# Two-layer graph network on one core: the stage between the layers is done block by block inside the first layer's walk

## The chip, the cores and the metric

One core of a Trainium2 chip. The time is the device time of one launch in microseconds (us), median over runs. An engine is named as in the profile: PE (TensorE), PEld (its weight loads), DVE (VectorE), ACT (ScalarE), POOL (GpSimd), SP (SyncE, used for DMA queues only).

## The reference

12500 nodes with 128 features, 400000 edges sorted by destination.

```python
h = relu(layernorm(x))
x = x + (segment_sum(edge_weight[:, None] * h[src], dst) @ W.T + b)      # layer 0
h = relu(layernorm(x))
# layer 1, per edge: up = h @ W_up (scaled); silu MLP of edge_attr_8 -> weights;
# up[src] times edge_attr_4 and weights -> 256 message values; segment_sum over dst; @ W_out
x = x + layer1(h, edge_attr_4, edge_attr_8)
```

## The kernel before, in words

Features of all nodes lie in SBUF in `arena`, 98 blocks of 128 nodes. First the normalised rows are written to a table in HBM (`h0_table`), staged in the second half of `agg`. Each layer is then a *walk* over the edges: 625 items of 5 tiles of 128 edges. Five items are a body (`BODY`, 125 of them), five bodies a macro (`CH`, 25 of them), for which 125 tiles of edge data are loaded and transposed at once (`load_edges`, `turn`, `copy_turned`; a "prep").

For each tile POOL issues one indirect DMA that gathers 128 rows of 512 B from the layer's table into one of 25 slots of `rows` (L364). PE multiplies the gathered rows with a one-hot matrix (`hot`, made by DVE: destination minus the item's `base`, 64 columns wide) and DVE adds the 64 sums of an item to `agg` at the item's base (`add_sums`). ACT turns source indices into `picks` for the item five places on. POOL may run 25 slots ahead: before it fills the slots of an item it waits for the picks and for the item five places back to be used (`L.used`). Destinations are sorted, so the bases rise through the nodes.

Between the walks stands the middle stage, 14 groups of 7 blocks (`GB`, `NBG`): ACT copies the sums out of `agg`, PE multiplies with W and adds the bias (`linear`), DVE adds x and takes row statistics (`add_x`, `row_stats`, `row_scales`), ACT normalises (`norm_step`), PE transposes (`turn_rows`), DVE copies, PE multiplies with the layer-1 weights (`table_rows`), ACT copies, and SP stores x and the new rows to `x1_table` and `up_table`. POOL clears `agg` behind it. When all is stored (`table_ready`), SP loads layer 1's first edge data, nine DMAs; PE and ACT run six rounds of transposition (`turn` r=0 to 5; r=2 to 5 for the MLP's inputs) and the MLP for the first item, and the second walk starts. At the end 14 groups are multiplied with `w_out` and stored.

Each engine runs its program in order; `after(eng, turn, semaphore, value)` is a wait followed by an increment of a semaphore of the engine's own. Some fallback of several passes exists (`passes`), with these inputs there is one pass.

The tables behind the one-hot matrices: `base_i`, `base_neg` (one partition, 651 values) are written by `make_plan`; the first one stands ahead of the walk, and each pass ends with another.

Of the kernel before, what the change touches and what calls it, by code (L numbers as in the profile page):

```python
# [6 lines left out]
P = 128  # L7
G = 5
W = 64
BODY = 5  # L10
SLOTS = G * BODY
CH = 5
# [13 lines left out]
def build_gnn(nc, x, src, dst, ea4, ea8, ew, W0, b, Wus, Wuv, A1, b1, A2, b2, A3, Wos, Wov, out):  # L26

    f32, i32, bf16 = mybir.dt.float32, mybir.dt.int32, mybir.dt.bfloat16  # L30
# [22 lines left out]
    PREPS = M + 1  # L53

# [4 lines left out]
    with ExitStack() as ctx:  # L59
# [7 lines left out]
        agg = sb("agg", [P, 2 * NODES])  # L67
# [19 lines left out]
        base_neg = sb("base_neg", [1, NIT + 26])  # L87
        small = sb("small", [P, 4])
# [42 lines left out]
        spare = lambda i: agg[:, NODES + i * GW:NODES + (i + 1) * GW]  # L131
        sums_st, h_st, h_turn, up_st = (spare(i) for i in range(4))
# [13 lines left out]
        b_mlp, b_turn = bank[6], bank[7]  # L146

# [21 lines left out]
        sums_in = sem("sums_in")  # L169
        lin_ready = sem("lin_ready"); x1_ready = sem("x1_ready"); x1_stored = sem("x1_stored")  # L170
        h_turned = sem("h_turned"); h_copied = sem("h_copied")
        up_ready = sem("up_ready"); up_out = sem("up_out"); up_stored = sem("up_stored"); up_saved = sem("up_saved")
# [3 lines left out]
        class Layer:  # L176

            def __init__(self, n):
# [3 lines left out]
                self.loads = (3, 3 + 2 * PAIRS)[n]  # L182
                self.table = (h0_table, up_table)[n]
                self.plan = s("plan")
                self.plan_step = s("plan_step")
                self.meta_in = s("meta_in")
                self.floats = s("floats")
# [56 lines left out]
        def _(sp):  # L244
# [14 lines left out]
            def load_edges(L, prep, macro):  # L259

                after(sp, sp_turn, L.turned, L.rounds * prep + 1)
                for to, of in edge_data[L.n]:
                    sp.dma_start(to, tiles(of)[ds(MT * macro, MT), :]).then_inc(L.meta_in, 16)
                if L.n == 1:
                    items = ea8.rearrange("(i t b e) c -> i t b (e c)", b=16, e=8, t=G)
                    for q in range(PAIRS):
                        for k in range(2):
                            sp.dma_start(raw_ef[q:q + PAIRS * (IM - 1) + 1:PAIRS, :, k, :],
                                         items[ds(IM * macro, IM), min(2 * q + k, G - 1), :, :]).then_inc(L.meta_in, 16)

            def load_all_edges(L):
# [6 lines left out]
                after(sp, sp_turn, L.meta_in, 16 * L.loads * (L.preps_before(passes) + 1))  # L278
# [15 lines left out]
            load_all_edges(layers[0])  # L294

            sp.sem_inc(up_saved, 1)
            with sp.Fori(0, NBG) as t:
                sp.wait_ge(x1_ready, t + 2)
                sp.dma_start(rows_of(x1_table, t), cut(arena[:, ds(t * GW, GW)])).then_inc(x1_stored, 16)
                sp.wait_ge(up_out, t + 2)  # L300
                sp.dma_start(rows_of(up_table, t), cut(up_st)).then_inc(up_stored, 16)
                after(sp, up_saved, up_stored, 16 * t + 16)
            sp.wait_ge(x1_stored, 16 * NBG)
            sp.sem_inc(table_ready, 1)
            sp.sem_inc(layers[1].turned, 1)
            load_edges(layers[1], 0, 0)
# [25 lines left out]
        def _(pool):  # L332
# [6 lines left out]
            nc.gpsimd.memset(agg[:, 0:NODES], 0.0).then_inc(agg_zeroed, 1)  # L339
# [3 lines left out]
            for L in layers:  # L343
                pool.sem_inc(L.used, (G, 2 * G)[L.n])
                if L.n == 1:
# [695 lines left out]
```

## Time and profile before

| | |
|---|---|
| median of 3 runs | 8232.62 us (8232.42 to 8233.53) |
| the profiled execution | 8235.03 us, span 8233.3 us |
| POOL busy | 5941.4 us, 72% |
| PE busy | 5217.8 us, 63% |
| DVE busy | 3654.6 us, 44% |
| ACT busy | 2991.5 us, 36% |
| mean granted PE clock | 0.973 of full |

The span is the time from the first to the last instruction on the core. Shares are averages over stages with different limits, so the stages are looked at one by one.

### The profile page before, as it was taken

To read this page: it belongs to the slowest core of one execution; us is meant where nothing else is said; L and a number is where in the kernel's file an instruction comes from. 1 tells how busy PE (TensorE), PEld (TensorE's weight loads), DVE (VectorE), ACT (ScalarE), POOL (GpSimd) and SP (SyncE) were. 2 spreads that over 40 slices of the span, in tenths; PEclk is the share of its full clock that TensorE was granted. 3 is DMA by queue.
4 is the path that set the end of the run, shared out by engine and by line. 5 is a ranking of instruction groups with operands and counts; after the bars stand their busy time and mean duration, and the time that the engine had idled before them with its cause. 6 is when DMAs were issued, how large, how long until landed. Compare 5 with 4: busy or idle time off the path is not lost.

```text
span 8233.3 us, 137632 instructions
## 1 busy us (share of the span) xinstructions
PE 5217.8 (63%) x28267; PEld 4503.8 (55%) x28267; DVE 3654.6 (44%) x11935; ACT 2991.5 (36%) x9290; POOL 5941.4 (72%) x6273
## 2 busy tenths in 40 slices
PE   2433343343343343343678888888888888888887
PEld 2333333333333333333567777777777777777776
DVE  3222222222222222222346666666666666666664
ACT  2000000000000000000247676676676667667665
POOL 5777777777777777777337777777777777777773
PEclk9999999999999999999879999999999999999999
DMA  4222222222222222222122222222222222222223
GB/s 106 54 54 53 53 54 53 53 54 53 54 54 54 53 54 54 53 54 53 49 72 57 57 62 57 57 62 57 57 62 57 57 62 57 57 61 58 57 58 94
DMA packets 358741, 482.72 MB, mean 59 GB/s; under 512 B 171005, under 2 KB 252561, under 8 KB 358592
## 3 DMA queue, kind: packets, MB, share of 16 engines
q0 software_dynamic: 200000, 410.00, 19.0%
q1 hardware_dynamic: 157044, 70.83, 3.2%
q10 hardware_dynamic: 1676, 1.67, 0.1%
q8 instruction: 6, 0.10, 0.0%
q14 instruction: 15, 0.12, 0.0%
HBM read 456.42 MB, written 25.67 MB: 59 GB/s over the span
## 4 chain that ended last, share of the span: by engine, by line
POOL 43%; issue 30%; PE 14%; ACT 6%; DMA 2%; POOLq 2%; ACTq 2%; DVE 1%; SPq 0%; DVEq 0%
POOL rows L364 43%; PE bank L930 4%; ACT arena L373 3%; PE bank L868 3%; PE bank L879 2%; PE bank L862 2%; DMA rows<-up_table,picks 2%; ACT arena L447 1%; POOLq L218 1%; PE bank L843 1%; PE bank L855 1%; ACTq L373 1%; DMA out_dram<-arena 1%; ACT agg L392 1%; PE bank L969 0%
## 5 line engine op out<-in xcount | busy, mean ns | idle before, releaser
L364 POOL DMA_INDIRECT rows<-h_table,picks x3125 | 2956.0, 946 | 1020.7 <-issue 951.9
L364 POOL DMA_INDIRECT rows<-up_table,picks x3125 | 2953.4, 945 | 1002.5 <-issue 930.1
L918 PE MATMUL bank<-hot,rows 128*128 128x64 f32 x6250 | 1482.7, 424 | 2371.8 <-DMA rows<-h_table,picks 2371.8
L918 PEld LDWEIGHTS bank<-hot,rows 128*128 128x128 f32 x6250 | 1379.8, 329 | 2477.3 <-issue 1972.5
L373 ACT ACTIVATE arena<-rows,arena 128x128 f32<-128x128 f32 x6250 | 1784.9, 362 | 51.4 <-issue 18.4
L930 PEld LDWEIGHTS bank<-hot,scratch 128*128 128x128 f32 x12500 | 1624.2, 198 | 318.5 <-DVE scratch L722 187.0
L373 ACT ACTIVATE picks<-src_t 128x5 int32 (+1 forms) x1260 | 260.4, 207 | 4216.7 <-DMA rows<-h_table,picks 3649.8
L930 PE MATMUL bank<-hot,scratch 128*128 128x64 f32 x12500 | 1607.6, 277 | 118.4 <-DVE scratch L722 118.4
L668 DVE TENSOR_TENSOR agg<-bank,agg 128x64 f32 x626 | 140.6, 225 | 2852.0 <-PE bank L918 2851.2
L879 PE MATMUL bank<-a_pair,scratch 128*128 128x256 f32 (+1 forms) x3756 | 984.3, 372 | 0.0
L708 DVE TENSOR_REDUCE arena<-arena 128x64 f32<-128x192 f32 x1250 | 535.0, 428 | 804.4 <-ACT arena L373 789.8
L697 DVE TENSOR_TENSOR arena<-rows,bank 128x128 f32<-128x128 f32 x2500 | 681.9, 314 | 349.0 <-DMA rows<-up_table,picks 342.9
L686 DVE TENSOR_SCALAR hot<-iota_free,dst_t,w_edge 128x64 f32<-128x64 f32 x3125 | 757.5, 327 | 131.0 <-issue 78.2
L719 DVE TENSOR_TENSOR scratch<-arena,bank 128x384 f32<-128x384 f32 x1250 | 804.6, 644 | 1.0 <-PE bank L879 1.0
L862 PE MATMUL bank<-arena,a_blocks 128*128 (+1 forms) x2016 | 552.2, 397 | 208.5 <-ACT scratch L456 203.3
L879 PEld LDWEIGHTS bank<-a_pair,scratch 128*128 128x128 f32 x3756 | 639.4, 198 | 36.4 <-issue 0.6
L868 PE MATMUL bank<-arena,a_pair 128*128 (+1 forms) x1254 | 564.6, 533 | 133.5 <-ACT arena L447 114.5
L447 ACT ACTIVATE arena<-bank,b_col 128x480 f32 (+1 forms) x504 | 556.9, 1105 | 181.0 <-PE bank L862 178.3
L862 PEld LDWEIGHTS bank<-arena,a_blocks 128*128 128x128 f32 x2016 | 360.6, 199 | 281.8 <-issue 129.4
L722 DVE TENSOR_TENSOR scratch<-arena,bank 128x128 f32<-128x128 f32 x1250 | 391.1, 313 | 0.0
L868 PEld LDWEIGHTS bank<-arena,a_pair 128*128 128x128 f32 x1254 | 204.2, 193 | 332.2 <-issue 318.6
L456 ACT ACTIVATE scratch<-bank,b_col 128x384 f32<-128x384 f32 x627 | 355.1, 566 | 51.9 <-PE bank L868 45.4
(95 smaller groups left out, 1921.3 us busy)
## 6 DMA issues: line engine op xcount, KB each, us to landing
rows<-h_table,picks POOLq DMA_INDIRECT x3125, 2.5
rows<-up_table,picks POOLq DMA_INDIRECT x3125
arena<-in_edge_attr_dram SPq DMA_DIRECT2D x162, 100.0 KB
arena<-in_edge_attr_dram SPq DMA_DIRECT2D x27, 250.0 KB
h_table<-agg SPq DMA_DIRECT2D x14, 448.0 KB, 6.1
x_table<-arena SPq DMA_DIRECT2D x14, 448.0 KB, 3.0
up_table<-agg SPq DMA_DIRECT2D x14, 448.0 KB, 3.0
arena<-x_table SPq DMA_DIRECT2D x14, 448.0 KB, 3.9
```

The costliest lines, as they stand in the source:

```text
L364: pool.indirect_dma_start(out=rows[:, s, :], out_offset=None, in_=L.table[:, :], in_offset=bass.IndirectOffsetOnAxis(ap=picks[:, s:s + 1], ...
L373: return nc.scalar.activation(to, of, ACT.Copy, **k)
L447: nc.scalar.activation(hid1[:, ds((n % 2) * BODY * PAIRS, BODY * PAIRS), :].rearrange("p q (b e) -> p e b q", e=NE8) [:, 2 * r:2 * r + 2], ...
L686: last = v.tensor_scalar(hot[:, THIRD[j], t, :], iota_free[:, :], dst_t[:, ds(col + t, 1)], w_edge[:, ds(col + t, 1)], ALU.is_equal, ALU.mult)
L697: last = v.tensor_tensor(scaled[g][:, :, :, 5 + i, :].rearrange("p c k u -> p k c u"), rows[:, G * j + a:G * j + z, :].rearrange("p k (c u ...
L708: v.tensor_reduce(scaled[g][:, 0, :, 4, :], scaled[g][:, 1, :, 5:8, :].rearrange("p k i u -> p k u i"), axis=AX.X, op=ALU.add).then_inc(L. ...
L719: v.tensor_tensor(msg[g][:, :, 1:4, :], four[:, :, 1:4, :], wts[:, 0].unsqueeze(2).to_broadcast([P, 2 * (z - a), 3, MUL]), ALU.mult)
L862: last = mm(b_mlp[:, 16 * BODY * PAIRS * i:16 * BODY * PAIRS * (i + 1)], a1_blocks[:, 2 * r + i, :], ef_t[:, :, ds((n % (2 * CH)) * BODY * ...
L868: mm(b_mlp[:, 0:PAIRS * P].rearrange("p (q e) -> p q e", q=PAIRS), a2_pair[:, :], hid1[:, ds((n % 2) * BODY * PAIRS + PAIRS * j, PAIRS), : ...
L879: last = mm(to[:, :, 64 * (2 * q - a):64 * (2 * q - a + k)], hid2[:, THIRD[j], q, :], a3_pair[:, :].rearrange("p (h x) -> p h x", h=2)[:, ...
L918: last = mm(b_sums[j][:, 0:W], rows[:, G * j + t, :], hot[:, third, t, :], start=t == 0, stop=t == G - 1)
L930: last = mm(b_sums[j][:, W * half:W * (half + 1)], msg[g][:, 2 * k + half, :, :].rearrange("p c u -> p (c u)"), hot[:, third, a + k, :], s ...
```

## The change

The middle stage is cut into single blocks, and each becomes a *step* that ACT, PE and DVE run within the first walk, at items 0, 2 and 4 of each body (`STEPS`): the block of 128 nodes that lies below the current base goes through the linear map, normalisation and product, and SP stores it to both tables. There are 375 such steps for 96 blocks, so a block is usually done several times with the same result; the last two blocks are done after the walk. `agg` is cleared by DVE, 128 columns a step, behind the block. Which block is next stands in a new table `block_i`, made by `make_blocks` ahead of the walk and read into a register by ACT, DVE and SP. In a step PE first transposes the rows that the step before has normalised, and then does the linear map.

Further: the second half of `agg` is cleared by DVE ahead of the first walk, once the first table is stored; the plan, the casts and the block table stand behind this clear; the loads of the MLP's inputs have a semaphore of their own (`ef_in`), so that layer 1's first three loads are issued before the second table stands; `w_out` is put together by DVE at the end of layer 1; the plan at the end of each pass is gone; DVE's `hot` is made one item ahead, after the sums are added.

```diff
+    STEPS = (0, 2, 4)
+    NST = len(STEPS)
+    LAST = NB - 2
...
+        agg_all = sb("agg", [P, P + 2 * NODES])
+        agg = agg_all[:, P:P + 2 * NODES]
+        sums_st, x1_st, h_st, h_turn, up_st = (scratch[:, P * i:P * (i + 1)] for i in range(5))
+        b_lin, b_turned, b_up = (bank[i][:, 0:P] for i in range(3))
...
 SP
+            def store_x1(t, at):
+                after(sp, sp_turn, x1_out, t + 1)
+                sp.dma_start(x1_table[ds(at, P), :], x1_st).then_inc(x1_stored, 16)
+            def store_up(t, at):
+                after(sp, sp_turn, up_out, t + 1)
+                sp.dma_start(up_table[ds(at, P), :], up_st).then_inc(up_stored, 16)
+            def store_body(p, m, c):
+                n = m * CH + c
+                for q, j in enumerate(STEPS):
+                    t = (p * NBODY + n) * NST + q
+                    item = n * BODY + j
+                    block_at = lambda i: sp.value_load(block_i[0:1, ds(i, 1)], min_val=0, max_val=NODES - 2 * P)
+                    store_x1(t, block_at(item + 1))
+                    store_up(t, block_at(item if q == 0 else item - 1))
...
+            load_edges(layers[1], 0, 0, feats=False)
+            store_x1(done, LAST * P)
+            store_up(done, sp.value_load(block_i[0:1, NIT:NIT + 1], min_val=0, max_val=NODES - 2 * P))
+            store_x1(done + 1, (LAST + 1) * P)
+            store_up(done + 1, LAST * P)
+            store_up(done + 2, (LAST + 1) * P)
+            after(sp, sp_turn, x1_stored, 16 * (done + 2))
+            after(sp, sp_turn, up_stored, 16 * (done + 3))
             sp.sem_inc(table_ready, 1)
+            load_edges(layers[1], 0, 0, ends=False)
...
 POOL
-                    pool.wait_ge(layers[0].walked, 1)
-                    nc.gpsimd.memset(agg[:, NODES + 4 * GW:2 * NODES], 0.0).then_inc(agg_zeroed, 1)
-                    with pool.Fori(0, NBG) as t:
-                        after(pool, pool_turn, lin_ready, NH * t + 2 * NH)
-                        nc.gpsimd.tensor_copy(agg[:, ds(t * GW, GW)].rearrange("p (b n) -> p b n", n=P),
-                                              zeros[:, :].unsqueeze(1).to_broadcast([P, GB, P])).then_inc(agg_zeroed, 1)
-                    pool.wait_ge(table_ready, 2)
...
 ACT
+            def up_rows(t):
+                after(act, act_turn, up_done, t + 1)
+                after(act, act_turn, up_stored, 16 * t)
+                copy(up_st, b_up, scale=INV_UP).then_inc(up_out, 1)
+            def step(t, at):
+                after(act, act_turn, lin_done, t)
+                copy(sums_st, agg[:, ds(at, P)]).then_inc(st_in, 1)
+                up_rows(t)
+                after(act, act_turn, st_var, t + 1)
+                nc.scalar.activation(deviations[:, 0:1], spread[:, 0:1], ACT.Sqrt).then_inc(st_sd, 1)
+                after(act, act_turn, st_scales, t + 1)
+                nc.scalar.activation(h_st, x1_st, ACT.Relu, bias=scales[:, 1, 0:1], scale=scales[:, 0, 0:1]
+                                     ).then_inc(st_normed, 1)
...
+                        after(act, act_turn, L.blocks, p + 1)
                     copy_turned(L, p, 0, 0)
...
+                            if L.n == 0 and j in STEPS:
+                                seq = n * BODY + j
+                                after(act, act_turn, L.added, p * (NIT + 1) + seq + 2)
+                                at = act.value_load(block_i[0:1, ds(seq + 1, 1)], min_val=0, max_val=NODES - 2 * P)
+                                step((p * NBODY + n) * NST + STEPS.index(j), at)
...
 DVE
+            def make_blocks(L, p):
+                def then(ins, k):
+                    ins.then_inc(L.plan_step, 1)
+                    dve.wait_ge(L.plan_step, 6 * p + k)
...
+                now = base_neg[:, 0:NIT + 1]
+                then(v.tensor_scalar(block_i[:, :], now, -1.0 / P, None, ALU.mult), 1)
+                then(v.tensor_scalar(block_f[:, :], block_i[:, :], float(P), None, ALU.mult), 2)
+                then(v.tensor_tensor(block_i[:, :], block_f[:, :], now, ALU.add), 3)
+                then(v.tensor_scalar(block_i[:, :], block_i[:, :], 0.0, float(P), ALU.is_gt, ALU.mult), 4)
+                then(v.tensor_tensor(block_f[:, :], block_f[:, :], block_i[:, :], ALU.subtract), 5)
+                then(v.tensor_scalar(block_i[:, :], block_f[:, :], float(-P), 0.0, ALU.add, ALU.max), 6)
+                dve.sem_inc(L.blocks, 1)
...
+            def copy_turned_rows(t):
+                dve.wait_ge(st_turned, t + 1)
+                dve.wait_ge(up_done, t)
+                v.tensor_copy(h_turn, b_turned).then_inc(h_copied, 1)
+            def step(t, at):
+                copy_turned_rows(t)
+                dve.wait_ge(lin_done, t + 1)
+                dve.wait_ge(x1_stored, 16 * t)
+                dve.wait_ge(st_normed, t)
+                v.tensor_tensor(x1_st, b_lin, arena[:, ds(at, P)], ALU.add).then_inc(x1_out, 1)
+                if not isinstance(at, int):
+                    v.tensor_copy(agg_all[:, ds(at, P)], zeros[:, :])
+                dve.wait_ge(x1_out, t + 1)
+                v.bn_stats(stats[:, 0, :], x1_st).then_inc(st_stats, 1)
...
+                v.bn_aggr(moments[:, 0, :], stats[:, 0, :]).then_inc(st_stats, 1)
...
+                v.tensor_scalar(spread[:, 0:1], moments[:, 0, 1:2], EPS, None, ALU.add).then_inc(st_var, 1)
+                dve.wait_ge(st_sd, t + 1)
+                v.reciprocal(scales[:, 0, 0:1], deviations[:, 0:1]).then_inc(st_inv, 1)
...
+                v.scalar_tensor_tensor(out=scales[:, 1, 0:1], ...).then_inc(st_scales, 1)
...
+                    if L.n == 0:
+                        add_sums(L, p, seq, j)
...
+                        make_hot(p, seq + 1, n + (j + 1) // BODY, (j + 1) % BODY)
+                        if j in STEPS:
+                            at = dve.value_load(block_i[0:1, ds(seq + 1, 1)], min_val=0, max_val=NODES - 2 * P)
+                            step((p * NBODY + n) * NST + STEPS.index(j), at)
+                        continue
...
+                if L.n == 0:
+                    dve.wait_ge(table_ready, 1)
+                    v.memset(agg[:, NODES:2 * NODES], 0.0)
                 with dve.Fori(0, passes) as p:
+                    make_plan(L, p)
                     floats(L, p, 0)
+                    next_plan(L, p)
+                    if L.n == 0:
+                        make_blocks(L, p)
...
+                    done = passes * NBODY * NST
+                    step(done, LAST * P)
+                    step(done + 1, (LAST + 1) * P)
+                    copy_turned_rows(done + 2)
...
 PE
+                if r == 2:
+                    after(pe, pe_turn, L.ef_in, 16 * 2 * PAIRS * (prep + 1))
...
+            def turn_rows(t):
+                after(pe, pe_turn, st_normed, t)
+                pe.wait_ge(h_copied, t)
+                nc.tensor.transpose(b_turned, h_st, ident[:, :]).then_inc(st_turned, 1)
+            def linear(t):
+                pe.wait_ge(x1_out, t)
+                pe.wait_ge(st_in, t + 1)
+                mm(b_lin, sums_st, w_t[:, :], start=True, stop=False)
+                mm(b_lin, ones[0:1, :], bias_row[0:1, :], start=False, stop=True).then_inc(lin_done, 1)
+            def table_rows(t):
+                pe.wait_ge(up_out, t)
+                pe.wait_ge(h_copied, t + 1)
+                mm(b_up, h_turn, w_up[:, :], start=True, stop=True).then_inc(up_done, 1)
...
                                 last.then_inc(L.sums, 1)
                                 if first and j == 0:
                                     turn(L, p, m + 1, 0)
+                                if j in STEPS:
+                                    t = (p * NBODY + n) * NST + STEPS.index(j)
+                                    turn_rows(t)
+                                    linear(t)
+                                    table_rows(t)
```

## Rows read from the trace of the kernel before

**Rows 1.** Stretches: us, then busy us (instructions) per engine, PE clock, DMA share, GB/s

```profile
1000.00:2000.00 1000.00, 396.27 (x1656) 366.17 (x1656) 232.06 (x967) 37.45 (x181) 756.48 (x800) 1.00 0.20 54
...
3985.00:4210.00 225.00, 183.51 (x712) 142.28 (x711) 81.87 (x311) 68.01 (x169) 23.61 (x19) 0.74 0.22 63
```

**Rows 2.** Groups of the first walk, 165 to 3985 us: busy, mean ns, idle before

```profile
L364 POOL DMA_INDIRECT rows<-h_table,picks x3055 | 2889.7, 946 | 930.9 <-issue 930.9
...
L686 DVE TENSOR_SCALAR hot<-iota_free,dst_t,w_edge 128x64 f32<-128x64 f32 x3055 | 740.6, 327 | 128.0 <-issue 76.4
```

**Rows 3.** Waits of POOL from 4200 us on: us in total, times, longest

```profile
POOL rows L364 <- DVE scratch L722: 34.0, 70, 5.9
```

**Rows 4.** Timeline, POOL's first and last gather of the first walk

```profile
80.93 1.14 POOL L364 DMA_INDIRECT rows<-h_table,picks  x1 [68.83 <-ACT picks L373]
...
3987.91 0.94 POOL L364 DMA_INDIRECT rows<-h_table,picks  x1 [0.30 <-issue]
```

**Rows 5.** Timeline at 2011 us, a gather beside DVE's one-hot matrices

```profile
2011.24 1.20 DVE L686 TENSOR_SCALAR hot<-iota_free,dst_t,w_edge 128x64 f32<-128x64 f32 x5
2011.84 0.97 POOL L364 DMA_INDIRECT rows<-h_table,picks  x1 [0.30 <-issue]
```

**Rows 6.** The first table's stores: duration min/median/max, first and last start; landing times

```profile
L288 SPq DMA_DIRECT2D h_table<-agg x14: 424/1557/1645, 55.1 to 73.2; - x14
...
DMA to landing us min/median/max: 2.5/3.2/6.3
```

**Rows 7.** Timeline of DVE and ACT at the start of the first walk

```profile
74.34 0.54 DVE L645 TENSOR_SCALAR base_neg<-base_f,flag 1x651 f32<-1x651 f32 x1
...
75.67 0.29 DVE L660 CAST ends_f<-raw_ends 125x256 f32<-125x256 int32 x1 [0.60 <-issue]
...
78.86 0.28 ACT L373 ACTIVATE src_t<-bank 128x125 f32<-128x125 f32 x1 [14.04 <-PE bank L855]
...
88.47 0.23 DVE L668 TENSOR_TENSOR agg<-bank,agg 128x64 f32 x1 [0.82 <-issue]
```

**Rows 8.** Timeline of the end of the first walk and the middle's start

```profile
3993.11 0.22 DVE L668 TENSOR_TENSOR agg<-bank,agg 128x64 f32 x1 [5.97 <-PE bank L918]
...
3994.91 7.57 POOL L348 MEMSET agg<- 128x8960 f32 x1 [6.06 <-DVEq L766]
...
3995.13 7.38 DVE L773 COPY w_out<-raw_w_out 32x32 f32<-32x32 f32 x1 [0.59 <-DVE flag L648]
```

**Rows 9.** Timeline of the middle: one linear block and one group's normalisation; a clear

```profile
4003.23 0.80 PE L969 MATMUL bank<-w_t,agg 128*128 128x128 f32 x2 [10.35 <-DVE w_out L777]
...
4004.68 0.80 PE L969 MATMUL bank<-w_t,agg 128*128 128x128 f32 x2
...
4014.77 1.45 DVE L589 BATCH_NORM_STATS2 stats<-arena 128x6 f32<-128x128 f32 x7
...
4018.26 2.80 ACT L392 ACTIVATE agg<-arena,scales 128x128 f32<-128x128 f32 x7 [0.63 <-DVE scales L604]
...
4195.74 3.04 DVE L746 MEMSET agg<- 128x3584 f32 x1 [0.74 <-issue]
```

**Rows 10.** Chain that ended last, crossing to layer 1: start us, us, what

```profile
4191.51 2.98 DMA up_table<-agg
...
4204.04 4.10 DMA arena<-in_edge_attr_dram
...
4216.42 1.97 PE bank L843 x8
```

**Rows 11.** Timeline of POOL: first gather of layer 1, and the 26th

```profile
4214.82 0.98 POOL L364 DMA_INDIRECT rows<-up_table,picks  x1 [37.84 <-ACT picks L373]
...
4248.90 0.94 POOL L364 DMA_INDIRECT rows<-up_table,picks  x1 [3.11 <-DVE scratch L722]
```

**Rows 12.** Timeline of the second walk's end

```profile
8141.46 0.29 DVE L673 TENSOR_TENSOR agg<-bank,agg 128x128 f32 x1 [1.84 <-PE bank L930]
...
8143.47 1.79 ACT L373 ACTIVATE rows<-agg 128x1024 f32 x2 [3.38 <-DVEq L766]
```

More of the change, by code:

```diff
@@ L277, in load_all_edges @@
                     load_edges(L, L.preps_before(p) + PREPS, 0)
-                after(sp, sp_turn, L.meta_in, 16 * L.loads * (L.preps_before(passes) + 1))
+                after(sp, sp_turn, L.meta_in, 16 * 3 * (L.preps_before(passes) + 1))
+                if L.n == 1:
+                    after(sp, sp_turn, L.ef_in, 16 * 2 * PAIRS * (L.preps_before(passes) + 1))
             sp.sem_inc(layers[0].turned, 1)
@@ new lines, in _ @@
+            with sp.Fori(0, passes) as p:
+                load_edges(L, L.preps_before(p) + 1, 1)
+                after(sp, sp_turn, L.blocks, p + 1)
+                with sp.Fori(0, M - 2) as m:
+                    store_body(p, m, 0)
+                    load_edges(L, L.preps_before(p) + m + 2, m + 2)
+                    with sp.Fori(1, CH) as c:
+                        store_body(p, m, c)
+                for m in (M - 2, M - 1):
+                    store_body(p, m, 0)
+                    load_edges(L, L.preps_before(p) + m + 2, 0)
+                    with sp.Fori(1, CH) as c:
+                        store_body(p, m, c)
@@ L801, in _ @@
-                    with dve.Fori(0, NBG - 1) as t:
-                        add_x(t + 1)
-                        row_stats(t + 1, NBG + t + 1, 0)
-                        copy_turned_rows(t)
-                        dve.wait_ge(normed, NBG + t + 1)
-                        row_scales(NBG + t + 1, 0)
-                    copy_turned_rows(NBG - 1)
+                    done = passes * NBODY * NST
+                    step(done, LAST * P)
+                    step(done + 1, (LAST + 1) * P)
+                    copy_turned_rows(done + 2)
@@ new lines, in _ @@
+                    after(dve, dve_turn, h_copied, done + 3)
+                    v.memset(agg[:, (LAST - 2) * P:NODES], 0.0)
+                    v.tensor_copy(b_iota, iota_free[:, :])
+            dve.wait_ge(w_in, 16 * len(loads))
+            v.tensor_copy(w_out[0:MUL, 0, 0:MUL], raw_w_out[0:MUL, 0:MUL])
+            v.tensor_scalar(w_out[0:MUL, 1, 0:MUL], raw_w_out[0:MUL, MUL:2 * MUL], INV_R3, None, ALU.mult)
+            for i in range(3):
+                lo = MUL * (i + 1)
+                last = v.tensor_copy(w_out[lo:lo + MUL, :, MUL + i:MUL + i + 3 * MUL - 2:3],
+                                     raw_w_out[lo:lo + MUL, 0:2 * MUL].rearrange("p (k w) -> p k w", k=2))
@@ L810, in _ @@
+            last.then_inc(w_set, 1)
             dve.sem_inc(fin_out, NH)
@@ L993, in _ @@
-                    pe.wait_ge(w_set, 1)
-                    linear(0)
-                    linear(1)
-                    with pe.Fori(0, NBG - 2) as t:
-                        turn_rows(t)
-                        linear(t + 2)
-                        table_rows(t)
-                    for t in (NBG - 2, NBG - 1):
-                        turn_rows(t)
-                        table_rows(t)
+                    done = passes * NBODY * NST
+                    for t in range(2):
+                        turn_rows(done + t)
+                        linear(done + t)
+                        table_rows(done + t)
```

212 lines of the change are left out of this document (66 added, 146 removed).

## The prediction, made before the changed kernel was run

> **What bounds the kernel now.** I read the stretches first, then the groups and waits of the walks, then the timelines where the stages meet. In the first walk POOL is busy 756 of 1000 us, PE 396, DVE 232, ACT 37 [rows 1]. POOL's remaining quarter is not waiting for anybody: of the 930.9 us that it is idle ahead of its gathers, 930.9 are its own issue time [rows 2]. One gather takes 946 + 305 ns; from the first to the last it is (3987.91 - 80.93) / 3124 = 1.2506 us each [rows 4], so an item of five takes 6.25 us and a body 31.3 us. The walk's length is 3125 gathers, whatever the other engines do in their three quarters of idle time, as long as they keep up. The second walk has the same pace; there POOL waits only 34.0 us in all for DVE's products, most of it at its start [rows 3].
>
> Between the walks POOL gathers nothing. It stops at 3987.91 [rows 4] and begins again at 4214.82, and after 25 gathers it stalls until 4248.90 because the first item's MLP isn't through [rows 11]. This is where time can be won: in 3985 to 4210 us POOL is busy for 23.6 of 225 us, with clears [rows 1].
>
> **The change part by part.** I measure everything in the time at which POOL's gathers start, as these set the end.
>
> *Ahead of the first walk.* Before, ACT's first copy of source indices is at 78.86 [rows 7] and the first gather 2.07 us later [rows 4]. Now DVE waits for the first table: the last store is issued at 73.2 for some 1.6 us and lands about 3.2 us later, so it stands at 78.0 [rows 6]. Then DVE clears 12544 columns; the row is 3.04 us for 3584 [rows 9], so 10.6 us, to 88.6. Two plan tables at 0.54 each to 89.7, cast and its gap 1.1 us [rows 7], a small add 0.2, then the six dependent passes of make_blocks over 626 values on one partition. The nearest row has 0.54 [rows 7]; two of the six have two tensor inputs and will be slower, and each hands over to the next: I take 3.9 (bounds 3.2 and 4.8). ACT waits for them, so its copy comes at 95.0 instead of 78.9: **+16** (14 to 20). Nothing hides this, since every gather needs picks. PE's four transpositions run beside make_blocks and are done first (cast at 90.9, and 75.67 to 78.86 is 3.2 us [rows 7]).
>
> *The steps in the walk.* One step, in dependent order: ACT reads its register (DVE's reading costs up to 0.82 [rows 7]) and copies 128 columns, 0.45 with handover (seven in 2.80 [rows 9]); PE's linear block 1.45 (4003.23 to 4004.68 [rows 9]); DVE's add about 0.35; statistics of one block 0.28 (seven in 1.45 [rows 9]) plus a handover of 0.15; the small operations up to the start of ACT's Relu: 4014.77 to 4018.26 less the 1.45 is 2.04 us for seven blocks, of which the aggregation of the other six goes, so about 1.3; Relu 0.5. From ACT's copy to Relu's end: 0.45 + 1.5 + 0.35 + 0.43 + 1.3 + 0.5 = 4.5 us. With add_sums, two register loads and the wait for the item, the chain on DVE holds it for some 6 to 7 us. All that DVE does in a body is then 3 x 6.5 + 2 x 2.3 (an item without a step: load 0.8, add 0.25, five one-hots 1.2) = 24 us against 31.3 of POOL. PE: its items take 2.4 each, the step adds a transposition, the linear block and a product, 0.72 + 1.45 + 0.72, so 5 x 2.4 + 3 x 2.9 = 21 us. POOL is covered further by its 25 slots: an item's use may be late by four items, 25 us. SP has two register loads and two issues a step, in 10 us; each 64 KB store must land before the next step writes its buffer, and a 448 KB store lands in 2.98 [rows 10]. The stores add 48 MB to a walk whose DMA share is 0.20 [rows 1]. All this costs nothing while the cover stands; without it, every us by which a body exceeds 31.3 costs 125 us. For collisions with the gathers I add **+2** (0 to 16).
>
> *The crossing.* The last gather lies at T (3987.91 before) and its item's sums are added at T + 5.2 [rows 4, 8]. Now the last item has a step: transposition and linear block 2.2, add, statistics and small operations 2.1, then the last add_sums with its register load 1.1: T + 10.6. Two steps more at 4.5: T + 19.6. Transposition 0.75, copy 0.35, product 0.8, copy 0.45, store 2.98 [rows 10]: the second table stands at T + 25 (18 to 35). Before it stood at 4191.51 + 2.98 = 4194.49 [rows 10], T + 206.6. **-181.6**. In it goes also DVE's 7.38 us for w_out, which stood on the path because it began beside POOL's clear of 7.57 us [rows 8].
>
> *Layer 1's start.* Which wait ends last here? The picks no longer wait for the MLP's inputs, so the first gather comes some 4 us after the table instead of 4214.82 - 4194.49 = 20.3 [rows 10, 11]. But POOL fills 25 slots and then needs the first item mixed, and this needs the MLP's inputs, which are still loaded after the table. Before they landed at 4204.04 + 4.10 = 4208.14, 13.65 after the table; three loads ahead of them go, 1.1 us: 12.5. From the first round that turns them to the 26th gather it was 4216.42 to 4248.90 = 32.5 [rows 10, 11]. So the 26th gather comes at 12.5 + 0.1 + 32.5 = 45.1 after the table instead of 54.4: **-9.3** (-5 to -17), and not the 16 us of the first gather. POOL's stall grows from 3 to about 10 us.
>
> *The end.* DVE's last plan goes (from 8141.75, the end of the add, to ACT's copy at 8143.47 are 1.7 us [rows 12]): -1.2. w_out is now put together here, but with POOL idle its small copies need about 1 us beside ACT's copy of 1.79 [rows 12], so nothing.
>
> **Sum.** 16 + 2 - 181.6 - 9.3 - 1.2 = -174.1; 8233.3 - 174.1 = 8059.2 us of span. The profiled execution took 8235.03, the median of the runs is 8232.62, 0.7 less than the span. So **8059**, 2.1% faster. Adding up the terms' bounds and leaving out the unlikeliest corners gives 8043 to 8085 for this case.
>
> **A rule that speaks against it.** DVE's clear in a step is a copy from SBUF to SBUF, new in the walk and beside POOL's gathers, 375 times. A bound from rows: the clear of 128 columns is at least 3.04 x 128 / 3584 = 0.11, and with the fixed part of a small operation 0.17 to 0.3 us. What rows show: beside DVE's five one-hot operations a gather took 0.97 instead of 0.94 [rows 5], and with 3055 of them in the walk the mean is 946 [rows 2]. POOL and DVE can lock each other out, though: a copy of 32x32 took 7.38 us beside POOL's clear [rows 8]. The Trainium skill (SBUF — State Buffer, "SBUF: two separate sides") has that rule: the port pair that DVE and GpSimd share is an exclusive lock, an fp32 SBUF-to-SBUF copy takes it, and a DMA issued by GpSimd then can't write its descriptors. Rows 8 agree with the lock; rows 5 don't show a gather held for an operation's length, but a one-hot isn't a plain copy.
>
> **Rivals.** (a) *The clear holds up POOL*: each of 375 clears delays a gather by its whole length, 0.17 to 0.3 us: +64 to +113 in place of +2, 8121 to 8170. For it: rows 8. Against it: rows 5, and that POOL has a gap of 0.30 us between gathers into which a clear of 0.17 that has waited for the gather's end fits. (b) *The steps overrun the gathers* (the slower side): the steps are a serial chain over three engines with some ten handovers; if DVE's step takes S, a body takes 3 S + 4.6, which passes 31.3 at S = 8.9 and eats the whole gain of 174 us (1.4 us a body) at S = 9.4. At S = 10.5, 36.1 x 125 adds 600 us: 8660. For it: each register load and wait is priced from a kernel where the engines sit idle. Against it: 24 of 31.3 us by the rows, and steps at items 4 and 0 alone are neighbours. (c) *The start costs less and layer 1's start gains more*: the table stands early enough, or the MLP's rounds run faster than before, as PE's granted clock in the middle was 0.74 [rows 1]: up to -22 more, 8037. (d) *Nothing changes*: the middle's time goes into the walk one to one; that is (b) at exactly S = 9.4, and very unlikely to hit.
>
> **How the numbers follow.** Forecast 0.74, (a) 0.11, (b) 0.05, (c) 0.09, (d) 0.01. Forecast and (c) together are 0.83; with their bounds the range is 8036 to 8100. Within 0.2% (16 us, about what a measurement of this kernel tells from no change) only (d), 0.01; slower (b), 0.05; faster 0.94.
>
> **What the new profile would show.** POOL's first gather at 97 and a DVE clear of 10.6 us ahead of it; a mean of 946 ns and only issue idle through the walk, the last gather at 4004 to 4006; the second table at most 35 us later; first gather of layer 1 soon after it, then a stall of about 10 us ahead of the 26th. Wrong would be: POOL waiting for PE's matrices or ACT's picks inside the first walk (b), gathers longer than 0.95 beside the clears (a), a step's chain on DVE near 9 us.

## The result and the profile after

The changed kernel takes 8050.78 us (median of 4 runs, 8050.48 to 8051.19) against 8232.52: ratio 0.978, interval 0.9763 to 0.9797, 181.7 us less. Predicted were 8059 us and a range of 8036 to 8100. The profiled execution has a span of 8048.8 us and took 8050.52.

Stretches of the changed kernel; columns as in [rows 1]:

```profile
1000.00:2000.00 1000.00, 605.69 (x2328) 515.02 (x2328) 388.75 (x1733) 153.37 (x565) 756.41 (x800) 1.00 0.25 66
...
3985.00:4050.00 65.00, 35.97 (x131) 29.20 (x130) 17.15 (x76) 11.55 (x40) 27.54 (x30) 1.00 0.21 56
```

The steps are in the walk: PE's busy time rose from 396 to 606 of 1000 us, DVE's from 232 to 389, ACT's from 37 to 153, and POOL's stayed at 756. The gap between the walks is gone as a stretch.

POOL's gathers in the first walk (200 to 3900 us; busy, mean ns, idle before), and its waits from 4010 us on, answering to [rows 2, 3]:

```profile
L403 POOL DMA_INDIRECT rows<-h_table,picks x2960 | 2798.7, 946 | 902.0 <-issue 902.0
```

```profile
POOL rows L403 <- issue: 920.0, 3019, 0.3
POOL rows L403 <- DVE scratch L812: 41.9, 88, 6.7
POOL rows L403 <- ACT picks L412: 34.1, 18, 28.9
```

A gather still takes 946 ns, and all of POOL's idle time in the walk is its own issue. Timeline of POOL: the first gathers of both walks, the last of the first walk, and the 26th of the second [rows 4, 11]; DVE's clear ahead of the first; and on the chain that ended last the second table's last store and the last load of the MLP's inputs [rows 10]:

```profile
81.98 10.51 DVE L837 MEMSET agg<- 128x12544 f32 x1 [6.10 <-issue]
...
99.62 1.14 POOL L403 DMA_INDIRECT rows<-h_table,picks  x1 [87.44 <-ACT picks L412]
...
4005.53 0.94 POOL L403 DMA_INDIRECT rows<-h_table,picks  x1 [0.30 <-issue]
...
4035.41 0.94 POOL L403 DMA_INDIRECT rows<-up_table,picks  x1 [28.93 <-ACT picks L412]
...
4072.04 0.94 POOL L403 DMA_INDIRECT rows<-up_table,picks  x1 [5.74 <-DVE scratch L812]
```

```profile
4027.40 1.54 DMA up_table<-scratch
...
4034.87 4.41 DMA arena<-in_edge_attr_dram
...
4039.42 1.98 PE bank L912 x8
```

From these the time can be told stage by stage, each from one start of a gather to another. The last gather of all starts at 8131.90 before and at 7950.40 after.

| stage | before | after | difference | predicted |
|---|---|---|---|---|
| to the first gather | 80.93 | 99.62 | +18.7 | +16 |
| first walk (first to last gather) | 3906.98 | 3905.91 | -1.1 | +2 |
| last gather to second table | 206.58 | 23.41 | -183.2 | -181.6 |
| second table to 26th gather | 54.41 | 43.10 | -11.3 | -9.3 |
| 26th to last gather | 3883.00 | 3878.36 | -4.6 | 0 |
| last gather to the end | 101.40 | 98.40 | -3.0 | -1.2 |
| sum | 8233.3 | 8048.8 | -184.5 | -174.1 |

### The profile page after: what moved, and what is told of

Read it like the earlier page. It is cut to its first block, busy times and chain, and to the rows that moved or that the text cites. A ratio compares the mean times of both kernels' runs of the same rounds, so it can differ in the third digit from the quotient of the medians.

```text
span 8048.8 us, 162972 instructions
## 1 busy us (share of the span) xinstructions
PE 5880.6 (73%) x30223; PEld 4965.9 (62%) x30223; DVE 4201.8 (52%) x14666; ACT 3379.7 (42%) x10632; POOL 5915.3 (73%) x6258
## 4 chain that ended last, share of the span: by engine, by line
POOL 43%; issue 29%; PE 15%; ACT 5%; DMA 2%; POOLq 2%; ACTq 2%; DVE 1%; DVEq 0%; SPq 0%; PEldq 0%
POOL rows L403 43%; PE bank L1021 5%; PE bank L937 3%; ACT arena L412 3%; PE bank L948 3%; PE bank L931 2%; DMA rows<-up_table,picks 1%; POOLq L228 1%; ACT arena L486 1%; PE bank L912 1%; PE bank L924 1%; ACTq L412 1%; DMA out_dram<-arena 1%; ACT agg L431 0%; DVE scratch L812 0%
## 5 line engine op out<-in xcount | busy, mean ns | idle before, releaser
L735 DVE TENSOR_SCALAR hot<-iota_free,dst_t,w_edge 128x64 f32<-128x64 f32 x3130 | 774.0, 337 | 116.0 <-issue 75.2
L742 DVE COPY scratch<-bank 128x128 f32<-128x128 f32 x378 | 110.2, 291 | 1064.2 <-PE bank L955 1023.8
L412 ACT ACTIVATE scratch<-bank 128x128 f32<-128x128 f32 x378 | 104.9, 278 | 1157.2 <-PE bank L966 1157.2
```

What stands on the lines that cost most here:

```text
L412: return nc.scalar.activation(to, of, ACT.Copy, **k)
L735: last = v.tensor_scalar(hot[:, THIRD[j], t, :], iota_free[:, :], dst_t[:, ds(col + t, 1)], w_edge[:, ds(col + t, 1)], ALU.is_equal, ALU.mult)
```

## Experiments

The time of one and the same kernel wanders, and the wander has a plain form: in some executions a gather of the first walk takes 945 to 946 ns in the mean, in others 947 to 948, so that 6250 of them differ by up to 19 us. Where an effect is smaller than that, stages of the profiled executions are compared instead of whole times. The table at the end of this section has both.

**The changed kernel again**, run beside three others, as a measure of that wander.

> The changed kernel once more, beside the next three on the same chip, since a gather's mean time has been seen at 944 to 947 ns from one execution to the next, which alone moves 6250 gathers by up to 19 us. Every theory: within 20 us of 8055, and the stages other than the two walks as in its first profile, within 1 us.

Median 8050.85, but one run at 8066.67, and the profiled one has a span of 8064.9 with gathers of 948 ns. Its walks are 3912.8 and 3885.5 (26th to last) instead of 3905.9 and 3878.4; the stages between them are 23.5 and 43.0. So the rows "first walk" and "26th to last gather" of the table above show nothing of the change: 1.1 and 4.6 us are less than what two executions of one kernel differ by.

**DVE's clear behind the first one-hot matrices** (the plan, cast and block table no longer wait for the first table):

```diff
-                    dve.wait_ge(table_ready, 1)
-                    v.memset(agg[:, NODES:2 * NODES], 0.0)
...
                         make_hot(p, 0, 0, 0)
+                        dve.wait_ge(table_ready, 1)
+                        v.memset(agg[:, NODES:2 * NODES], 0.0)
```

> DVE's clear of the second half of agg (10.5 us) and its wait for the first table stand behind the first one-hot matrices instead of ahead of the plan. My theory (the start is a serial chain table, clear, plan, blocks, picks): the first gather comes when the table stands, at about 82 instead of 99.6 us, the clear runs beside the first gathers and costs nothing, because 25 slots cover it: 8034 us against 8050.8. Rival (the clear locks POOL out of the shared port): the gathers beside it wait up to 10.5 us, 8044 us. Rival (the clear's time was hidden anyway): 8051 us.

Median 8058.79, but the kernel before took longer beside it as well (median 8243.83, where it was 8232.52 beside the changed kernel), so the profiled executions are compared: span 8040.8, 8.0 less than the changed kernel's, with gathers of 945 ns here and 946 there. The first gather comes at 83.31. Timeline of DVE and POOL in this kernel:

```profile
84.75 0.94 POOL L403 DMA_INDIRECT rows<-h_table,picks  x1 [0.30 <-issue]
85.74 10.51 DVE L844 MEMSET agg<- 128x12544 f32 x1 [2.56 <-DMA raw_w<-in_edge_weight_dram]
86.00 11.22 POOL L403 DMA_INDIRECT rows<-h_table,picks  x1 [0.30 <-issue]
...
97.52 0.94 POOL L403 DMA_INDIRECT rows<-h_table,picks  x1 [0.30 <-issue]
```

My theory of the start held: without the clear on the chain the first gather is 16.3 us sooner. My theory of the cover fell, and the rival was right: the third gather began 0.26 us after the memset and ended 0.97 us after the memset's end, so it got its work done only when DVE was through, and the walk grew by 9.5 us, to 3915.4.

**The clear in 98 memsets of 128 columns**, in the same place:

```diff
+                        for b in range(NB):
+                            v.memset(agg[:, NODES + b * P:NODES + (b + 1) * P], 0.0)
```

> As clear_late, but the clear of 12544 columns beside the first gathers is 98 memsets of 128 columns. In clear_late one gather took 11.2 us beside the one memset of 10.5. Theory (DVE's operation holds the port pair until it ends, and POOL's gather takes it in between): with short operations the gathers go on; none over 1.5 us, the walk back at about 3906 us, and about 16 us less than the changed kernel. Rival (POOL gets nothing as long as DVE has clears queued): one gather of 11 us or more again, as in clear_late, some 8 us less. Rival (the memsets take longer in parts, 0.17 us each are 16 us, and the first items come late for the 25 slots): POOL waits for matrices in its first 50 us.

Median 8033.36, 17.5 less than the changed kernel run beside it (8050.85). Timeline of DVE and POOL:

```profile
83.27 13.81 DVE L845 MEMSET agg<- 128x128 f32 x98
83.42 1.14 POOL L403 DMA_INDIRECT rows<-h_table,picks  x1 [71.23 <-ACT picks L412]
84.86 0.95 POOL L403 DMA_INDIRECT rows<-h_table,picks  x1 [0.30 <-issue]
...
96.11 0.94 POOL L403 DMA_INDIRECT rows<-h_table,picks  x1 [0.30 <-issue]
```

DVE is busy with clears without a break for 13.8 us, and the gathers go on every 1.25 us. The expected total held; that DVE's queue of clears keeps POOL out is refuted. The same columns, cleared in one operation, held a gather for that operation's length, and cleared in short ones held none. Each short memset takes 0.165 us, at whatever point of a gather it begins, so neither engine is seen to wait for the other here; whether the long one differs from them in more than its length is not shown.

**The clear on ACT:**

```diff
+                    if L.n == 0:
+                        act.wait_ge(table_ready, 1)
+                        act.wait_ge(agg_zeroed, 1)
+                        copy(agg[:, NODES:2 * NODES].rearrange("p (b n) -> p b n", n=P),
+                             zeros[:, :].unsqueeze(1).to_broadcast([P, NB, P])).then_inc(agg_zeroed, 1)
```

> As clear_late, but ACT makes the clear, one copy of a repeated zero block to 12544 columns, behind the first picks. Theory (only DVE and POOL share a port pair): no gather over 1.2 us, ACT is away for 10 to 11 us, which 25 slots cover; first gather at 83, walk 3906 us, 16 us less than the changed kernel. Rival (any write of that length to SBUF holds up the gathers): one gather of 11 us as in clear_late. Rival (ACT's picks come too late): POOL waits for picks behind its 25th gather.

Median 8033.90. Timeline of ACT and POOL:

```profile
83.28 10.64 ACT L412 ACTIVATE agg<-zeros 128x12544 f32<-128x12544 f32 x1
84.11 1.14 POOL L403 DMA_INDIRECT rows<-h_table,picks  x1 [71.93 <-ACT picks L412]
85.55 0.94 POOL L403 DMA_INDIRECT rows<-h_table,picks  x1 [0.30 <-issue]
...
94.29 0.94 POOL L403 DMA_INDIRECT rows<-h_table,picks  x1 [0.30 <-ACT picks L412]
```

A single operation of 10.64 us on ACT holds up no gather, so it isn't the writing of 12544 columns as such. The picks came in time. The median is 17 us less than that of the changed kernel run beside it.

**Three more copies in every step**, to columns that nobody reads:

```diff
+                    for k in range(3):
+                        v.tensor_copy(scratch[:, 1024 + k * P:1152 + k * P], zeros[:, :])
                     v.tensor_copy(agg_all[:, ds(at, P)], zeros[:, :])
```

> Each step in the walk makes three more SBUF-to-SBUF copies of 128x128 on DVE, to a part of SBUF that nobody reads, ahead of its clear. Measured for the present copy: 0.31 us each. Theory (POOL is not held up, DVE has time to spare): the walk's gathers stay at 1.250 us, 8051 us, within 4. Rival (each copy delays a gather by its length): 375 x 3 x 0.2 to 0.3 us, 8276 to 8388 us. Rival (DVE's step is close to POOL's pace and gets 0.6 to 0.9 us longer): 3 x 7.1 + 2 x 2.1 = 25.5 us a body against 31.3, still 8051.

Median 8063.92 (8047.60 to 8065.96; the spread is that of the gathers), span 8045.8. POOL's gathers from 200 to 3900 us in this kernel:

```profile
L403 POOL DMA_INDIRECT rows<-h_table,picks x2961 | 2798.3, 945 | 902.3 <-issue 888.9 <-PE bank L1006 6.7 <-ACT picks L412 6.7
```

There are 1125 more SBUF-to-SBUF copies, and a gather takes 945 ns in the mean; the first walk is 3904.5. The waits for PE and ACT in it are pieces of the usual 0.3 us of issue under another name, as the idle total of 902.3 shows. The rival that asks for 225 us or more is refuted. Why do short copies cost POOL nothing? The changed kernel's own trace shows who waits. Timeline of DVE's clear in a step, once ahead of a gather and once 0.63 us into one:

```profile
2000.12 0.22 DVE L752 COPY agg<-zeros 128x128 f32 x1
2000.19 0.96 POOL L403 DMA_INDIRECT rows<-h_table,picks  x1 [0.30 <-issue]
...
2011.44 0.95 POOL L403 DMA_INDIRECT rows<-h_table,picks  x1 [0.30 <-issue]
...
2012.07 0.36 DVE L752 COPY agg<-zeros 128x128 f32 x1
```

The second copy ends 0.99 us after its gather's start. So do all of this kind: of the 355 clears between 200 and 3900 us, the 191 that begin 0.53 to 0.72 us into a gather end 0.99 to 1.00 us after its start and take 0.28 to 0.46 us for it; the other 164 take 0.21 to 0.29, and no gather there is over 1.00. The waiting is on DVE's side, and DVE has time to spare.

**A step at all five items:**

```diff
-    STEPS = (0, 2, 4)
+    STEPS = (0, 1, 2, 3, 4)
```

with the stored blocks' indices to match.

> A step at all five items of a body, 625 instead of 375. From the trace two neighbouring steps begin 6.2 us apart on DVE, POOL's item takes 6.25. Theory (a chain of 6.2 us across ACT, PE and DVE, free only as long as it is shorter than an item): the chain becomes the bound by a little, mainly in the macro's first body, where transpositions and a cast add some 3 us: the walk grows by 0 to 80 us, 8051 to 8130 us, and POOL is seen to wait for picks or matrices inside the walk. Rival (the engines' busy time decides, DVE 0.39 and PE 0.61 busy in the walk, so two fifths of a body are free): nothing, 8051 us. Rival (each step costs some 9 us once the steps are packed): 5 x 9 x 125 = 5625 us of walk, 9770 us.

Median 8098.62, some 35 us more than clear_x4 run beside it (the spans say the same: 8083.9 against 8048.8 of the changed kernel, 35.1), and still 145 less than the kernel before. DVE's additions of an item's sums in it, behind the last gather at 4021.1:

```profile
4026.26 0.23 DVE L720 TENSOR_TENSOR agg<-bank,agg 128x64 f32 x1 [0.88 <-PE bank L1004]
4032.27 0.23 DVE L720 TENSOR_TENSOR agg<-bank,agg 128x64 f32 x1 [0.85 <-PE bank L1004]
4038.40 0.23 DVE L720 TENSOR_TENSOR agg<-bank,agg 128x64 f32 x1 [0.85 <-PE bank L1004]
4044.42 0.23 DVE L720 TENSOR_TENSOR agg<-bank,agg 128x64 f32 x1 [0.86 <-PE bank L1004]
4050.66 0.22 DVE L720 TENSOR_TENSOR agg<-bank,agg 128x64 f32 x1 [1.10 <-issue]
```

The steps follow each other in 6.0 to 6.2 us, just under POOL's 6.25. The walk grows by only 15.6 us, to 3921.5. But a backlog builds up that POOL's slots hide: in the second half of the walk an item's sums are added some 30.8 us after the start of its last gather, nearly the 31.3 us that 25 slots last, where it is 9.5 us in the changed kernel. With the slots full POOL does wait for picks, as expected. Its waits from 90 to 4030 us (the longest is the one ahead of the first gather):

```profile
POOL rows L403 <- ACT picks L412: 155.5, 167, 87.4
```

The other 166 come to 68 us, 18 more than 166 times POOL's usual 0.30. And the backlog must be worked off when the gathers end: from the last gather to the first of layer 1 it takes 49.5 us instead of 29.9. These two make up the 35. The busy shares had still room; the chain across three engines had none.

**The transposition behind the linear map**, with five steps and with three:

```diff
-                                    turn_rows(t)
                                     linear(t)
+                                    turn_rows(t)
```

> Five steps in a body, and the transposition behind the linear map. In five_steps the steps follow each other every 6.0 to 6.1 us (9.7 where a macro's transpositions come between), POOL's item takes 6.25, and the walk was 15.6 us longer and the crossing 20 us. Theory (the chain between two steps is DVE's add of the sums, ACT's copy, PE's linear map, DVE's add and small operations; with the transposition behind the linear map DVE waits for it and then copies, 0.45 + 0.3 us more): the cadence becomes 6.7 us, above the item, and the walk 625 x 0.5 to 0.75 = 310 to 470 us longer than POOL's 3906; 8380 to 8560 us. Rival (the transposition is off the chain in either place): as five_steps, 8086 to 8100 us.

This is five_tlast, with five steps. Median 8388.26, ratio 1.0195 (1.0179 to 1.021) to the kernel before the change, so the whole gain is gone. The two five-step kernels weren't run beside each other; by their spans, 8385.7 and 8083.9, the order is worth 302 us. POOL's waits from 200 to 4310 us, and the same additions of DVE:

```profile
POOL rows L403 <- issue: 951.9, 2816, 0.7
POOL rows L403 <- PE bank L1004: 272.3, 217, 3.6
POOL rows L403 <- ACT picks L412: 1.2, 4, 0.3
```

```profile
2014.01 0.22 DVE L720 TENSOR_TENSOR agg<-bank,agg 128x64 f32 x1 [1.48 <-PE bank L1004]
...
2020.62 0.23 DVE L720 TENSOR_TENSOR agg<-bank,agg 128x64 f32 x1 [0.88 <-issue]
```

A step takes 6.61 us here (6.5 in the median of the walk) instead of 6.0, more than an item's 6.25, and POOL waits for PE: the first walk is 4219.1 us, 313 more than POOL's own 3906. That is 6.75 us an item, as one addition in five comes 7.1 us after the one before, and two in each macro 7.8 and 9.0. This is rival (b) of the prediction made real, by 0.5 to 0.6 us a step.

> Undoes one part of the change: in a step PE makes the linear map first and the transposition of the previous step's rows behind it. Theory (with three steps in a body the chain of 6.0 us has room up to 31.3 / 3): the walk stays at 3905 us, the crossing to the second table grows by 0.5 to 1.5 us in all for three steps, so 8051 to 8053 us on a chip where the changed kernel takes 8051. Rival (the order matters everywhere in the walk, 0.45 us a step on DVE's chain): 375 x 0.45 = 170 us, 8220 us.

With three steps the same edit gives 8048.11: no difference that the wander would let one see. The first walk is 3903.0; from the last gather to the second table it is 23.95 instead of 23.41 and 23.49 in the two profiles of the changed kernel. So the order within a step, a part of this change, is worth half a microsecond here, and some 300 us with five steps. It also shows how far three steps are from the bound: half a microsecond more in each leaves the walk as it is.

**All nine loads of layer 1 behind the second table:**

```diff
-            load_edges(layers[1], 0, 0, feats=False)
...
-            load_edges(layers[1], 0, 0, ends=False)
+            load_edges(layers[1], 0, 0)
```

> Undoes one part: all nine loads of layer 1's first edge data are issued after the second table stands, as before the change. Theory (the 26th gather, held by the MLP's inputs, sets the start of the second walk, not the first gather): the first gather comes 10 to 14 us later, the stall ahead of the 26th shrinks from 5.7 to about nothing, and the time grows by the issue of three loads only, 1 to 3 us: 8053 us. Rival (the first gather counts): 8061 to 8065 us.

Median 8069.44, with gathers of 947 ns in the profiled run, so the stages count. From the last gather of layer 0 to the first of layer 1 it is 35.6 us instead of 29.9, to the 26th 69.9 instead of 66.5. Of the 5.7 us that the first gather loses 3.4 reach the 26th, and the stall ahead of it shrinks:

```profile
4048.50 0.95 POOL L402 DMA_INDIRECT rows<-up_table,picks  x1 [34.66 <-ACT picks L411]
...
4082.82 0.94 POOL L402 DMA_INDIRECT rows<-up_table,picks  x1 [3.33 <-DVE scratch L811]
```

The direction of the theory holds (the 26th gather counts, and three loads ahead of the six delay it); both sizes were off, 10 to 14 us for the first gather and 1 to 3 for the 26th. Part of the 3.4 us can be seen at the queue: three issues come first, 1.1 us, and then the third of the six loads takes 2.86 us to issue (3.77 in the kernel before), where in the changed kernel it takes 1.34.

**Clear on ACT, and the MLP's first inputs loaded in the last macro of the first walk:**

```diff
                     store_body(p, m, 0)
+                    if m == M - 1:
+                        load_feats()      # the six loads of raw_ef for layer 1's first item
...
-            load_edges(layers[1], 0, 0, ends=False)
```

> clear_act, and the six loads of the MLP's inputs for layer 1's first item are issued in the last macro of the first walk, since their place in arena is free by then. Theory: the first round that turns them no longer waits for a load (3.4 us of idle PE ahead of it in the changed kernel's profile); the 26th gather of layer 1 comes 2 to 4 us sooner after the last gather of layer 0 (66.5 us in the changed kernel), so 18 to 20 us less than the changed kernel in all. Rival (the loads on SP's queue delay the step's stores and with them the walk): POOL waits inside the last macro.

Median 8031.28 (8030.39 to 8033.09), ratio 0.976 (0.9747 to 0.9774) to before; the changed kernel beside it 8050.85. Last gather to 26th: 4052.20 - 3988.29 = 63.9 us, with clear_act alone 66.2. This is the fastest version that was run; against clear_act, run beside it, the median is 2.6 us lower and the stage 2.3.

| kernel | median us | span of the profiled execution | mean ns of a gather, 200 to 3900 us | first gather | first walk | last gather to 26th |
|---|---|---|---|---|---|---|
| changed | 8050.78 | 8048.8 | 946 | 99.62 | 3905.9 | 66.5 |
| changed, again | 8050.85 | 8064.9 | 948 | 100.05 | 3912.8 | 66.4 |
| clear_late | 8058.79 | 8040.8 | 945 | 83.31 | 3915.4 | 65.7 |
| clear_parts | 8033.36 | 8046.6 | 947 | 83.42 | 3912.6 | 66.3 |
| clear_act | 8033.90 | 8030.8 | 945 | 84.11 | 3904.8 | 66.2 |
| best | 8031.28 | 8029.0 | 945 | 82.96 | 3905.3 | 63.9 |

## Why the prediction came out as it did

*What bounds the kernel: right.* POOL's gathers set both walks, and the 225 us between them were what could be won. The first walk kept its 1.2503 us a gather although PE, DVE and ACT do half as much again or more beside it.

*The crossing: right*, T + 23.4 where T + 25 was worked out. Nearly all of the difference is the last store: its 64 KB landed 1.54 us after the issue where I took the 2.98 of a 448 KB one. Before it two small misses cancel: the last addition ends at T + 9.9, not 10.6, and from there to the end of the second of the two steps it is 9.6 us, not 9.0, as ACT's first copy waits 0.6 us behind the addition. Of the chain of one step I had 4.5 us; from ACT's copy at 4015.96 to the next at 4020.41 it is 4.45.

*The steps' cover: right.* That the chain holds DVE "for some 6 to 7 us" is what five_steps shows, 6.0 to 6.2. With three steps in five items that leaves room: POOL never waits in the walk, and tlast's longer step doesn't change it. The bound itself is real, as five_tlast shows, where all five items have a step and 6.5 to 6.6 us stand against 6.25. The prediction's S = 8.9 for three steps was not tested.

*The start: the term was mis-sized in two places that partly cancel.* The clear could begin at 81.98, not 78.0. I took 3.2 us as the stores' median landing time [rows 6], but that row counts POOL's first 16 gathers with the 14 stores; for the stores alone the trace gives 3.1, 6.1 and 6.3 us as shortest, median and longest. The last one is issued at 73.2 and lands at 79.3, and another 2.7 us pass before the clear. From the clear's start to ACT's first copy at 97.54 it was 15.6 us, not 17.0, mostly because the two plan tables, the cast and the small add took 1.0 us where I had 2.4; the block table took 93.52 to 97.19, 3.7 where I had 3.9. Together +18.7 instead of +16. That nothing hides it is right: clear_late and clear_act take 16 us of it away.

*Layer 1's start: the mechanism right* (the 26th gather counts and the MLP's inputs set it), sizes off in both directions: the first gather 6.5 us after the table instead of 4, the turning of the inputs at 10.5 instead of 12.5, the stall 5.74 instead of about 10; -11.3 instead of -9.3. The term that was mis-sized is that of the three loads that no longer stand ahead: I gave them 1.1 us, their issue time, but the inputs land 3.3 us sooner after the table (10.3 for 13.65), and putting the three loads back costs 3.4 (together). From the turning to the 26th gather it is 32.6 us where it was 32.5. So rival (c)'s faster rounds didn't come, although the clock that they were to come from did. The same rounds before and after:

```profile
4216.00:4226.00 10.00, 7.01 (x30) 6.51 (x30) 0.00 (x0) 1.40 (x4) 7.57 (x8) 0.50 0.20 53
...
4039.00:4049.00 10.00, 6.88 (x29) 6.38 (x30) 0.00 (x0) 1.27 (x3) 7.55 (x8) 1.00 0.20 54
```

PE's granted clock is 0.50 before, the lower of its two levels (1.2 GHz), and 1.00 after, the upper one (2.4 GHz); a round's eight products take 1.97 to 1.98 us in both. Ahead of it PE had been busy for 6.0 of 26 us before (4190 to 4216), and for 36 of 65 after (3985 to 4050).

*The end: here one step of the prediction was wrong.* It let the plan save 1.2 us and w_out cost nothing beside ACT's copy. From the start of the last addition to ACT's copy it is 1.68 us instead of 2.01, so 0.3 less and not 1.2. Timeline of this stretch in the changed kernel:

```profile
7960.02 0.29 DVE L725 TENSOR_TENSOR agg<-bank,agg 128x128 f32 x1 [1.86 <-PE bank L1021]
...
7960.47 0.17 DVE L870 COPY w_out<-raw_w_out 32x32 f32<-32x32 f32 x1 [0.16 <-DVE agg L725]
...
7960.74 0.64 DVE L874 COPY w_out<-raw_w_out 32x64 f32<-32x64 f32 x3
7961.70 1.79 ACT L412 ACTIVATE rows<-agg 128x1024 f32 x2 [3.06 <-PEq L1059]
```

w_out isn't beside ACT's copy but ahead of it: PE waits for it (`w_set`) before it lets ACT begin (`fin_ready`, L1059), so its 0.9 us took the place of the plan. It is small all the same, as its operations take 0.16 to 0.21 us each, against 7.38 for the first of them beside POOL's clear [rows 8]. The other 2.7 us lie in a loop of loads and stores of 448 KB that the change doesn't touch; from the last gather to the end it is 95.8 to 100.1 us in the kernels that leave it alone, so they are not put down to the change.

*The rule against it.* Rival (a) didn't come true; clear_x4 shows that copies of this length don't delay the gathers, even four in a row, and the clears' own times show that they wait for the gathers instead. But the two engines do block each other, and my reading of rows 5 as a mild effect would have misled me elsewhere: the same clear that I costed only as DVE's time at the start holds a gather for 10 us when it runs beside one. The Trainium skill (SBUF — State Buffer, "SBUF: two separate sides") says that the pair is held for the whole instruction and the loser blocks; clear_late's 11.22 us agree. The same page of the Trainium skill, in its section "Who interferes with whom", says that a DVE instruction with at most one SBUF input outside the two-port modes doesn't contend with GpSimd, and that PE and ACT wait for nobody. With the second clear_act agrees: ACT's copy took 10.64 us for 12544 columns, 0.85 ns each. A memset, which has no input, did contend in clear_late, as one long operation, so for it the measurement decides.

*The rest.* By the rows the forecast was 10.4 us too high, 8059.2 against a span of 8048.8. The crossing, layer 1's start and the end make 5.4 of it, the start of the first walk takes 2.7 back, and the two walks make 7.7: 3.1 (the 2 us for collisions, which didn't come, and 1.1) and 4.6. What the walks gained is less than the same kernel moves by from run to run, so that part of the distance is chance.

## What to carry to other kernels

Where one engine's instruction stream sets the pace, count the time in its instructions, from one start to another. A stage in which that engine stands idle can then be moved beside its work. The price is what must be made ready ahead (here 18.7 us before the first gather), and the condition is that the chain across the other engines, and not their busy shares, is shorter than the pacing engine's period. A queue of slots hides a chain that is too long until the queue must be emptied; look for the cost behind the last item. What doesn't depend on a late event shouldn't stand behind it: with the clear out of the way of plan and block table the kernel gains 17 us more (clear_act), and with the MLP's inputs loaded early 2 to 3 beyond that (best).

## What the runs showed of the hardware

- One DVE memset of 10.51 us held one of POOL's gathers for 11.22 us instead of 0.94; the same columns cleared in 98 memsets over 13.8 us held none, and one ACT copy of 10.64 us held none.
- Four 128x128 SBUF-to-SBUF copies in a row on DVE, 375 times, left the mean of a gather at 945 ns. In the changed kernel a copy that began 0.53 to 0.72 us into a gather ended 0.99 to 1.00 us after the gather's start (191 of 355), the others took their 0.21 to 0.29 us.
- From the first turning of the MLP's inputs to the 26th gather, with the MLP in between, it took 32.5 us at a granted clock of PE of 0.50 to 0.61, and 32.6 us at 1.00.
- A 64 KB store from SBUF landed 1.54 us after the start of its issue, a 448 KB one 2.98, and the last of 14 such stores in a row 6.1.
- The mean of a gather is 945 to 948 ns from one execution to another, which moves this kernel by up to 17 us (8049.33 to 8066.67, five runs side by side).
- With a register read for its address, ACT's copy of the sums starts 0.98 us after the end of the DVE add that it waits for (median of 125 steps; 0.89 in five_steps, 590 steps); with a fixed address, in the first step behind the walk, it was 0.58 (0.27 in five_steps).
